# A four-batch transformer kernel: the gated experts of one batch inside the diagonal attention of the next

## The chip, the core and the metric

The kernel runs on one core of a Trainium2 chip. The metric is the device time of one execution in microseconds (us). The engines have short names in the profile: PE is TensorE (matmuls), with PEld for its weight loads; DVE is VectorE, ACT is ScalarE, POOL is GpSimd, and SP is SyncE, whose queue issues every DMA here. Each engine runs its own instructions in program order and waits on semaphores for the others. PSUM has eight banks of 512 f32 columns; in the code bank n is `ps[:, n, :]`, bank 6 is also `OB` and bank 7 `YB`.

## The reference, cut to what matters

```python
x = _layernorm(x + _L0_attn_ref(x, ...), axis=-1)              # stage A: 16 heads, 512 tokens
x = _layernorm(x + _L0_xattn_ref(x, ctx, ctx, ...), axis=-1)   # stage B: 77 context rows
x = _layernorm(x + _L0_ffn_ref(x, ...), axis=-1)               # stage C: 8 experts, top 2, gelu
x = _layernorm(x + _L1_attn_ref(x, ...), axis=-1)              # stage D: diagonal attention
x = _layernorm(x + _L1_xattn_ref(ctx, x, ...), axis=-1)        # stage E: 16 heads, 512 + 77 keys
x = _layernorm(x + _L1_ffn_ref(x, ...), axis=-1)               # stage F: the gated experts

def _L1_attn_ref(...):      # D
    A = softmax(scores, axis=2)
    diag = jnp.diagonal(A, axis1=2, axis2=3)
    out = diag[..., None] * V
    return out.reshape(n, l, hid) @ W_o + b_o

def _L1_ffn_ref(...):       # F
    idx = jnp.argmax(logits, axis=-1)
    h = jax.nn.silu(g) * u                       # g, u: gate and up product of each expert
    ye = jnp.einsum('ebh,ech->ebc', h, down)
    y = jnp.einsum('ebc,be->bc', ye, onehot)
    ys = jax.nn.silu(x_ @ w_gate_s.T) * (x_ @ w_up_s.T) @ w_down_s.T
    return (y + ys).reshape(b, t, c)
```

x has 4 batches of 512 tokens with 128 features. Batches don't depend on each other.

## The kernel before

The four batches are computed one after the other, each through the stages A to F. There is no scheduler: for every engine there is one block of code that lists its instructions in order, and hand-placed semaphores (dictionaries `att`, `B_`, `C_`, `D_`, `F_`, and `next_head` for work done ahead) tie them together. `past(signal)` gives what a semaphore has reached before this batch, from the table `PER_BATCH`. All matmuls stand on line 507 (`mm`), transposes on 529, 551, 620 and 784.

**Attention, stages A and E** (`attention`). The 16 heads go in 8 pairs. In the loop over pairs p, PE computes the scores of pair p (`score`), the products for the row maxima of pair p+1 (`max_tile`, banks 6 and 7; DVE reduces them on line 1167), the weighted values and sums of pair p-1 (`weigh`, `total`), and the query and key projections of pair p+2 (`project_k`, `project_q`, banks 5 and 4). `max_rows` transposes the maxima (line 620) before the next pair. The last two pairs, 6 and 7, have nothing further to project, and the last has no maxima to form. Then come the output products `project_chunk`; between the seventh and the eighth of them stand the value products of the next batch (`next_values`), and behind the eighth two projections of it (`next_projections`). SP loads the next batch's attention weights into `att_w` as soon as the last projection of E is done (line 403).

**Stage D** (`diagonal_attention`). Queries, keys and values are projected, queries and keys split in a high and a low part (ACT line 1020, DVE line 1317), written to DRAM scratch and read back in another layout, in four quarters (`qk0` to `qk3`). There are 64 score products of 512 columns each, four per step e. PE writes them into eight banks in turn; DVE takes the maxima of two banks at once (line 1325, 32 instructions of 1024 columns); ACT forms exponentials with their sums (line 1028); POOL masks the diagonal and folds it (lines 480, 483), DVE sums it (line 1330). The spread products, the output product and the norm follow.

**Stage F** (`swiglu_experts`). The normalised x is transposed into `key32`. For j in 0 to 17 (nine experts, two halves c each) PE computes gate and up products, ACT silu (line 1045), DVE the product with up (line 1355), and for every second j PE the down product and DVE `accumulate` (four instructions on line 1279, one for the last expert on 1282). Between them stand the projections of pair 1 and the maxima of pair 0 of the next batch. Norm 7 and the store of the output end the batch.

PE fills waits for norms with unused products (`stay_warm`).

## Time and profile before

| | us |
|---|---|
| median of 3 runs | 1969.65 |
| lowest, highest | 1967.15, 1973.51 |
| the profiled execution | 1968.39 |
| its span, from first to last instruction | 1967.0 |
| PE busy | 1682.9 (86%) |
| DVE busy | 1344.6 (68%) |
| ACT busy | 806.4 (41%) |
| POOL busy | 832.4 (42%) |

A batch takes about 478 us: the first score of stage A stands at 1010.16 us in the third batch and at 1488.1 in the fourth. The profile follows back the chain of work that ended last: PE has 67% of it, DVE 11%, ACT 8%, DMA 5%, POOL 3%. A timeline row gives start, duration, engine, line, operation, output and inputs, the count of merged instructions, and in brackets how long the engine was idle before and what released it. An f32 matmul is recorded as two rows (x2). PEclk is the granted TensorE clock as a share of 2.4 GHz, 0.50 being 1.2 GHz.

### The profile page before, as it was taken

To read this page: it belongs to the slowest core of one execution; us is meant where nothing else is said; L and a number is where in the kernel's file an instruction comes from. 1 tells how busy PE (TensorE), PEld (TensorE's weight loads), DVE (VectorE), ACT (ScalarE), POOL (GpSimd) and SP (SyncE) were. 2 spreads that over 40 slices of the span, in tenths; PEclk is the share of its full clock that TensorE was granted. 3 is DMA by queue.
4 is the path that set the end of the run, shared out by engine and by line. 5 is a ranking of instruction groups with operands and counts; after the bars stand their busy time and mean duration, and the time that the engine had idled before them with its cause. 6 is when DMAs were issued, how large, how long until landed. Compare 5 with 4: busy or idle time off the path is not lost.

```text
span 1967.0 us, 23991 instructions
## 1 busy us (share of the span) xinstructions
PE 1682.9 (86%) x9200; PEld 1002.3 (51%) x9200; DVE 1344.6 (68%) x2065; ACT 806.4 (41%) x1365; POOL 832.4 (42%) x526
## 2 busy tenths in 40 slices
PE   2998668999999757899999884799999988489988
PEld 1446536445545644544654573554555456264445
DVE  3795475785687657588469664768757966567855
ACT  3442272443254327244335343644424523544421
POOL 0554252662056226266125532636504543335640
PEclk9999867999999986899999996789999999679989
DMA  8000210010000110001000011000100001200000
GB/s 330 1 1 29 71 41 13 1 65 11 6 1 1 76 35 30 13 1 65 11 6 1 1 76 49 26 2 1 65 12 6 1 1 77 60 3 1 1 1 6
DMA packets 31936, 58.90 MB, mean 30 GB/s; under 512 B 19868, under 2 KB 25552, under 8 KB 29264
## 3 DMA queue, kind: packets, MB, share of 16 engines
q1 hardware_dynamic: 31824, 57.38, 8.2%
q8 instruction: 73, 1.20, 0.3%
q14 instruction: 39, 0.32, 0.1%
HBM read 45.84 MB, written 11.53 MB: 29 GB/s over the span
## 4 chain that ended last, share of the span: by engine, by line
PE 67%; DVE 11%; ACT 8%; DMA 5%; POOL 3%; issue 3%; SPq 1%; DVEq 0%; POOLq 0%; ACTq 0%
PE ps L507 63%; ACT arena L1028 5%; DMA k_scratch<-arena 3%; DMA arena_r<-k_scratch 2%; POOL rstd L418 1%; PE ps L620 1%; PE ps L784 1%; DVE minus_max L1167 1%; DVE over_sum L1175 1%; ACT arena L969 1%; DVE arena L1247 1%; DVE stats L1078 1%; POOL arena L480 1%; DVE negm L1244 1%; PE ps L529 1%
## 5 line engine op out<-in xcount | busy, mean ns | idle before, releaser
L433 POOL TENSOR_TENSOR arena<-arena 128x1024 f32<-128x1024 f32 x224 | 543.9, 2428 | 415.7 <-ACT arena L969 397.3
L507 PE MATMUL ps<-arena_r 64*128 64x512 f32 (+3 forms) x2744 | 539.5, 436 | 132.6 <-DMA arena_r<-k_scratch 106.9
L507 PEld LDWEIGHTS ps<-arena_r 64*128 64x128 f32 (+2 forms) x2744 | 277.5, 195 | 440.5 <-ACT arena L969 117.2
L969 ACT ACTIVATE arena<-ps 128x1024 f32<-128x1024 f32 (+1 forms) x288 | 295.0, 1024 | 382.6 <-PE ps L507 382.6
L1167 DVE TENSOR_REDUCE minus_max<-ps 128x2 f32<-128x1024 f32 x224 | 269.6, 1204 | 121.2 <-PE ps L507 121.1
L507 PE MATMUL ps<-arena 128*64 128x512 f32 (+1 forms) x1152 | 298.9, 616 | 0.0
L1175 DVE RECIPROCAL over_sum<-ps 128x256 f32<-128x256 f32 x128 | 221.5, 1741 | 98.0 <-PE ps L507 98.0
L418 POOL TENSOR_TENSOR rstd<-veps,neg_half 128x2 f32<-128x2 f32 (+1 forms) x60 | 40.8, 696 | 460.4 <-DVE veps L1089 460.4
L1325 DVE TENSOR_REDUCE negm<-ps 128x2 f32<-128x1024 f32 x128 | 148.9, 1210 | 88.5 <-PE ps L507 88.5
L1028 ACT ACTIVATE arena<-ps,negm 128x512 f32<-128x512 f32 x256 | 171.5, 750 | 88.7 <-DVE negm L1325 88.6
L480 POOL TENSOR_TENSOR arena<-arena,ident 128x512 f32<-128x512 f32 x64 | 81.5, 1273 | 141.3 <-ACT arena L1028 141.3
L507 PEld LDWEIGHTS ps<-arena 128*64 128x64 f32 (+1 forms) x1152 | 66.0, 137 | 120.4 <-issue 119.1
L507 PE MATMUL ps<-keyh,att_w 128*128 128x512 f32 (+1 forms) x312 | 117.7, 430 | 9.7 <-DVE keyl L1106 9.7
L507 PE MATMUL ps<-arena_r,lift 64*128 64x512 f32 (+1 forms) x576 | 121.5, 416 | 0.0
L1045 ACT ACTIVATE arena<-ps 128x512 f32<-128x512 f32 x72 | 43.0, 598 | 168.8 <-PE ps L507 168.8
L1355 DVE TENSOR_TENSOR arena<-ps,arena 128x512 f32<-128x512 f32 x72 | 49.8, 692 | 86.9 <-ACT arena L1045 86.9
L507 PE MATMUL ps<-w1C_h,wqB_h 128*128 128x512 f32 x420 | 102.7, 398 | 0.0
L1180 DVE TENSOR_TENSOR arena<-arena,over_sum 128x512 f32<-128x512 f32 x56 | 100.3, 1792 | 0.3
L507 PEld LDWEIGHTS ps<-w1C_h,wqB_h 128*128 128x128 f32 x420 | 78.0, 190 | 15.9
L507 PE MATMUL ps<-key,gateF 128*128 128x512 f32 x144 | 81.0, 646 | 3.1 <-DVE key L1102 3.1
L507 PEld LDWEIGHTS ps<-keyh,att_w 128*128 128x128 f32 x312 | 63.8, 216 | 37.3 <-issue 17.5
L507 PEld LDWEIGHTS ps<-downF,arena 128*128 128x128 f32 x576 | 69.3, 192 | 15.3 <-issue 14.6
(213 smaller groups left out, 2345.7 us busy)
## 6 DMA issues: line engine op xcount, KB each, us to landing
att_w<-w_scratch SPq DMA_DIRECT2D x7, 3072.0 KB, 10.4
arena_r<-q_scratch SPq DMA_DIRECT2D x16, 256.0 KB
arena_r<-k_scratch SPq DMA_DIRECT2D x32, 128.0 KB
w_scratch<-arena_r SPq DMA_DIRECT2D x1, 3072.0 KB, 11.9
w_scratch<-att_w SPq DMA_DIRECT2D x1, 3072.0 KB, 21.0
att_wo<-woA_dram SPq DMA_DIRECT2D x4, 512.0 KB, 3.3
att_wo<-woE_dram SPq DMA_DIRECT2D x4, 512.0 KB, 11.7
q_scratch<-arena SPq DMA_DIRECT2D x8, 192.0 KB, 2.8
```

The costliest lines, as they stand in the source:

```text
L418: nc.gpsimd.tensor_tensor(rstd[0:rows, t], veps[0:rows, t], neg_half[0:rows, t], ALU.pow).then_inc(rstd_ok, 1)
L433: nc.gpsimd.tensor_tensor(acc[p % 2][0:r], first[0:r], pt[(nk * p + k) % SLOTS][0:r], ALU.add).then_inc(s["padd"], 1)
L480: nc.gpsimd.tensor_tensor(dg[e % 2], v, ident[:, None, :].to_broadcast([P, 4, P]), ALU.mult).then_inc(D_["mask"], 1)
L507: return pe.matmul(out, lhsT, rhs, start=start, stop=stop, skip_group_check=True)
L969: nc.scalar.activation(pt[i % SLOTS][0:n].rearrange("p (hh t) -> p hh t", hh=2), ps[0:n, 0:2, :], ACT.Exp).then_inc(s["prob"], 1)
L1028: nc.scalar.activation(ex[e % 2][:, T * i:T * i + T], ps[:, 4 * (e % 2) + i, :], ACT.Exp, bias=negm[:, c:c + 1], accum_out=sums[:, c:c + 1 ...
L1045: nc.scalar.activation(silu[j % 2], ps[:, 2 * (j % 2), :], ACT.Silu).then_inc(s["silu"], 1)
L1167: v.tensor_reduce(minus_max[:, q, :, 0], ps[:, 6:8, :], AX, ALU.max, negate=True).then_inc(s["negmax"], 1)
L1175: v.reciprocal(over_sum[:, c], ps[:, 3, c]).then_inc(s["recip"], 1)
L1180: v.tensor_tensor(ZT[p], ZT[p], over_sum[:], ALU.mult).then_inc(s["norm"], 1)
L1325: v.tensor_reduce(negm[:, c:c + 2], ps[:, bank:bank + 2, :], AX, ALU.max, negate=True).then_inc(s["negmax"], 1)
L1355: v.tensor_tensor(ht[e % 2][:, c, :], ps[:, 2 * (j % 2) + 1, :], silu[j % 2], ALU.mult).then_inc(s["h"], 1)
```

## The change

1. **Stage F of batch b-1 runs in stages C and D of batch b.** The transpose stands in stage C behind expert 4 (`experts_xt`), the copy to `key32` on ACT behind gelu 5. Slots j = 0 to 3 run around the projections of D and the DRAM round trip. Slots 4 to 17 are spread over the 64 score products, at n = 0, 4, 9, 13, 18, 22, 27, 32, 36, 41, 45, 50, 54, 59. Gate, up and down have banks 5, 6 and 7. The final norm (`experts_stats`, `experts_norm`) stands at the end of D and before the start of E. Batch 0 has no such work; that of batch 3 runs alone at the end.
2. Silu is written as tanh: ACT computes tanh(g/2), DVE (1 + tanh) * g (`gated`), then 0.5 * that * up (`hidden`): two DVE instructions of 512 columns for one.
3. **Stage D has five score banks instead of eight**, and DVE takes the maxima of one bank at a time (64 instructions of 512 columns). Stage C has three banks for down products instead of four.
4. **The projections and maxima of the next batch's first two pairs** move from F and its start to the last two pairs of E (`next_projections`, `next_max`), the split of its x from pair 7 to pair 6 on DVE. At the end of E the next batch's stage A follows at once.
5. The residual and norm of stage E go to a new tile `x6`; the output is stored from it. The 22 `stay_warm` products before D fall away in batches with experts; 22 are added ahead of the last experts.

```diff
@@ tensor: stage D @@
+                if experts:
+                    pe.wait_ge(F_["x32"], past(F_["x32"]) + 1)
+                    gate(0, 5)
+                    up(0, 6)
+                    route(F_, "rF")
+                    pe.wait_ge(idx_ok, past(idx_ok) + 1)
+                transpose_x(b, 3, x0, 0 if experts else 22)
                 pe.wait_ge(xl_ok, past(xl_ok) + 3)
                 for i in range(3):
                     mm3(ps[:, i, :], cols(split_w["wD"], slice(P * i, P * i + P)), XT).then_inc(s["qkv"], 1)
-                for e in range(HEADS):
...
+                if experts:
+                    for j in range(1, EARLY):
+                        gate_beside(j)
+                        up_beside(j)
+                        if j >= 3 and j % 2 == 1:
+                            down_beside((j - 3) // 2)
+                pe.wait_ge(s["v"], past(s["v"]) + 1)
+                for n in range(TILES):
...
+                    if n >= 5:
+                        pe.wait_ge(s["prob"], past(s["prob"]) + n - 4)
+                    mm(ps[:, n % 5, :], ks[u % 2][:, e % 4, 4 * i:4 * i + 4, :].rearrange("p c t -> p (c t)"),
+                       qs[u % 2][:, :, TH * (e % 4):TH * (e % 4) + TH]).then_inc(s["score"], 1)
+                    if experts and n in SLOTS_F:
+                        gate_beside(EARLY + SLOTS_F.index(n))
+                    if experts and n - 1 in SLOTS_F:
+                        up_beside(EARLY + SLOTS_F.index(n - 1))
+                    if experts and n - 2 in SLOTS_F:
+                        j = EARLY + SLOTS_F.index(n - 2)
+                        if j % 2 == 1:
+                            down_beside((j - 3) // 2)
+                if experts:
+                    down_beside(EXP)
@@ tensor: new functions @@
+            def down(d, bank):
+                pe.wait_ge(F_["h"], past(F_["h"]) + 2 * d + 2)
...
+            def gate_beside(j):
+                pe.wait_ge(F_["gated"], past(F_["gated"]) + j)
+                gate(j, 5)
+            def up_beside(j):
+                pe.wait_ge(F_["h"], past(F_["h"]) + j)
+                up(j, 6)
+            def down_beside(d):
+                pe.wait_ge(F_["acc"], past(F_["acc"]) + d)
+                down(d, 7)
@@ scalar: stage D @@
+                if b:
+                    gate_tanh(0)
                 x_hi(b, 3)
+                if b:
+                    gate_tanh(1)
                 s = D_
                 for i, src in enumerate((qd, kd)):
                     act.wait_ge(s["qk32"], past(s["qk32"]) + i + 1)
                     nc.scalar.copy(qk_hl[2 * i].bitcast(F32R), src).then_inc(s["hi"], 1)
@@ vector: stage D @@
+                for n in range(TILES):
...
+                    v.tensor_reduce(negm[:, n:n + 1], ps[:, n % 5, :], AX, ALU.max, negate=True).then_inc(s["negmax"], 1)
+                    if experts and n - 2 in SLOTS_F:
+                        gated(EARLY + SLOTS_F.index(n - 2))
+                    if experts and n - 3 in SLOTS_F:
+                        hidden(EARLY + SLOTS_F.index(n - 3))
+                    if experts and n - 4 in SLOTS_F:
+                        j = EARLY + SLOTS_F.index(n - 4)
+                        if j % 2 == 1:
+                            add_expert((j - 3) // 2)
+                    if e >= 2 and i == 3:
+                        diagonal_sum(e - 2)
+                if experts:
+                    if SLOTS_F[-1] + 4 >= TILES:
+                        add_expert(EXP - 1)
+                    diagonal_sum(HEADS - 2)
+                    add_expert(EXP)
+                    experts_stats()
@@ tensor: last pairs of stage E @@
+                    elif begin_next:
+                        next_projections(p + 2 - PAIRS)
                     if ahead:
                         max_rows(p + 1)
+                    elif begin_next:
+                        pe.wait_ge(h["negmax"], past(h["negmax"]) + TT)
+                        pe.wait_ge(s["recip"], past(s["recip"]) + 2 * (PAIRS - 1))
+                        head_rows(h, 3)
```

The order on PE at the start of the score loop of stage D, second batch; `arena_r` products are scores, and [waits ...] names semaphores. Before:

```order
L507 MATMUL ps<-keyh,wD_l 128x512
L507 MATMUL ps<-arena_r 128x512 [waits v_D,qk0_D]
L507 MATMUL ps<-arena_r 128x512 x7
L507 MATMUL ps<-arena_r 128x512 [waits prob_D] x8
L507 MATMUL ps<-arena_r 128x512 [waits prob_D,qk1_D]
```

and in the changed kernel, from the last of the early slots:

```order
L527 MATMUL ps<-downF,arena 128x128 [waits h_F,acc_F]
L527 MATMUL ps<-downF,arena 128x128 x7
L527 MATMUL ps<-arena_r 128x512 [waits qk0_D,v_D]
L527 MATMUL ps<-key,gateF 128x512 [waits gated_F]
L527 MATMUL ps<-arena_r 128x512
L527 MATMUL ps<-key,upF 128x512 [waits h_F]
L527 MATMUL ps<-arena_r 128x512 x3
L527 MATMUL ps<-key,gateF 128x512 [waits gated_F]
L527 MATMUL ps<-arena_r 128x512 [waits prob_D]
L527 MATMUL ps<-key,upF 128x512 [waits h_F]
L527 MATMUL ps<-arena_r 128x512 [waits prob_D]
L527 MATMUL ps<-downF,arena 128x128 [waits h_F,acc_F]
```

Between the scores stand gate, up and down products, each with a wait of its own for DVE.

On DVE, in the same loop, before (two banks per maximum):

```order
L1325 TENSOR_REDUCE negm<-ps 128x2 [waits score_D] x6
L1330 TENSOR_REDUCE diag<-arena 128x4 [waits fold_D]
L1325 TENSOR_REDUCE negm<-ps 128x2 [waits score_D] x2
L1330 TENSOR_REDUCE diag<-arena 128x4 [waits fold_D]
L1325 TENSOR_REDUCE negm<-ps 128x2 [waits score_D] x2
```

and after, from the first score on (line 1448 is `gated`, 1458 `hidden`, 1414 `accumulate`):

```order
L1509 TENSOR_REDUCE negm<-ps 128x1 [waits score_D] x3
L1448 SCALAR_TENSOR_TENSOR arena<-arena,ps 128x512 [waits silu_F]
L1509 TENSOR_REDUCE negm<-ps 128x1 [waits score_D]
L1458 SCALAR_TENSOR_TENSOR arena<-arena,ps 128x512 [waits down_F,up_F,gated_F]
L1509 TENSOR_REDUCE negm<-ps 128x1 [waits score_D] x3
L1448 SCALAR_TENSOR_TENSOR arena<-arena,ps 128x512 [waits silu_F]
L1509 TENSOR_REDUCE negm<-ps 128x1 [waits score_D]
L1458 SCALAR_TENSOR_TENSOR arena<-arena,ps 128x512 [waits up_F,gated_F]
L1509 TENSOR_REDUCE negm<-ps 128x1 [waits score_D]
L1414 SCALAR_TENSOR_TENSOR x<-ps,comb,x 128x128 [waits acc_F,down_F]
L1414 SCALAR_TENSOR_TENSOR x<-ps,comb,x 128x128 x3
```

The maxima are halved in width, and the experts' arithmetic stands between them.

## Rows read from the trace of the kernel before

**Rows 1.** Busy time by stretch; columns as in the first line.

```profile
core 0: us, PE busy (x) PEld busy (x) DVE busy (x) ACT busy (x) POOL busy (x), PEclk, DMA share, GB/s
713.80:731.05 17.25, 0.00 (x1) 0.01 (x1) 2.09 (x4) 1.92 (x3) 0.00 (x0) 0.59 0.40 89
731.05:778.10 47.05, 33.45 (x64) 17.01 (x64) 40.94 (x49) 40.68 (x121) 31.07 (x34) 0.65 0.09 35
951.10:1010.16 59.06, 56.42 (x253) 34.61 (x252) 33.77 (x89) 16.14 (x25) 1.39 (x2) 0.97 0.03 9
641.00:654.00 13.00, 9.41 (x45) 7.43 (x45) 7.91 (x21) 0.59 (x1) 2.67 (x3) 1.00 0.01 1
```

**Rows 2.** Timeline of PE in stage D, second batch.

```profile
713.37 0.40 PE L507 MATMUL ps<-keyh,wD_l 128*128 128x512 f32 x1
731.05 3.85 PE L507 MATMUL ps<-arena_r 128*128 128x512 f32 x9 [17.28 <-DMA arena_r<-k_scratch]
...
745.66 5.92 PE L507 MATMUL ps<-arena_r 128*128 128x512 f32 x12 [6.08 <-DMA arena_r<-k_scratch]
```

**Rows 3.** Timeline of ACT in stage D.

```profile
713.20 1.32 ACT L1020 CAST arena<-arena 128x512 fp32r<-128x512 f32 x2 [2.56 <-DVE arena L1314]
...
735.57 0.69 ACT L1028 ACTIVATE arena<-ps,negm 128x512 f32<-128x512 f32 x1
...
736.23 0.70 ACT L1028 ACTIVATE arena<-ps,negm 128x512 f32<-128x512 f32 x1
```

**Rows 4.** Timeline of DVE in stage D.

```profile
754.80 2.34 DVE L1325 TENSOR_REDUCE negm<-ps 128x2 f32<-128x1024 f32 x2
757.06 0.41 DVE L1330 TENSOR_REDUCE diag<-arena 128x4 f32<-128x256 f32 x1
757.39 2.34 DVE L1325 TENSOR_REDUCE negm<-ps 128x2 f32<-128x1024 f32 x2
...
786.38 0.69 DVE L1387 TENSOR_TENSOR res<-ps,arena 128x512 f32<-128x512 f32 x1 [0.60 <-PE ps L507]
```

**Rows 5.** Timeline of PE at both ends of stage F.

```profile
950.02 1.05 PE L507 MATMUL ps<-att_wo,res 128*128 128x128 f32 x8
...
956.32 2.08 PE L507 MATMUL ps<-key,gateF 128*128 128x512 f32 x2 [0.78 <-DVE key L1102]
...
1010.16 0.97 PE L507 MATMUL ps<-arena_r 64*128 64x512 f32 x6
```

**Rows 6.** Timeline of DVE: ahead of stage B, then in stage F.

```profile
644.38 0.69 DVE L1372 SCALAR_TENSOR_TENSOR res<-x_in,ps 128x512 f32<-128x512 f32 x1 [1.25 <-PE ps L507]
...
972.36 0.69 DVE L1355 TENSOR_TENSOR arena<-ps,arena 128x512 f32<-128x512 f32 x1 [1.72 <-ACT arena L1045]
972.97 0.68 DVE L1111 TENSOR_TENSOR arena_r<-ps,arena_r 128x512 fp32r<-128x512 f32 x1
...
1927.50 1.13 DVE L1279 SCALAR_TENSOR_TENSOR res<-ps,comb,res 128x128 f32<-128x128 f32 x4 [0.46 <-PE ps L507]
...
1932.72 1.12 DVE L1279 SCALAR_TENSOR_TENSOR res<-ps,comb,res 128x128 f32<-128x128 f32 x4 [0.46 <-PE ps L507]
```

**Rows 7.** Timeline of PE in the last two pairs of stage E.

```profile
906.54 0.50 PE L507 MATMUL ps<-keyh,att_w 128*128 128x512 f32 x1
...
908.05 0.65 PE L620 MATMUL ps<-ident,minus_max 128*128 128x128 f32 x4
...
922.83 0.66 PE L620 MATMUL ps<-ident,minus_max 128*128 128x128 f32 x4 [1.42 <-DVE minus_max L1151]
...
935.18 5.62 PE L507 MATMUL ps<-att_wo,arena 128*128 128x128 f32 x48
```

**Rows 8.** Timeline of DVE in pair 6 of stage E.

```profile
913.38 1.23 DVE L1167 TENSOR_REDUCE minus_max<-ps 128x2 f32<-128x1024 f32 x1 [1.99 <-PE ps L507]
```

**Rows 9.** DMA of the next batch's attention weights, stage E.

```profile
L403 SPq DMA_DIRECT2D att_w<-w_scratch x1: 327/327/327, 908.2 to 908.2; - x1
...
DMA to landing us min/median/max: 9.9/9.9/9.9
```

More of the change, by code:

```diff
@@ L495, in _ @@
                 inverse_roots(b, 6)
-                inverse_roots(b, 7)
+            batch[0] = BATCH
+            expert_inverse_roots()
         @block.tensor
@@ L590, in attention @@
             def attention(b, stage, nk, beside=None):
-                s = att[stage]
+                s, h = att[stage], next_head
                 qk0, max0, row0 = BEGUN[stage]
+                begin_next = beside is not None and b + 1 < BATCH
                 def project_k(p):
@@ L723, in attention @@
                 project_chunk(NC - 2)
-                if beside is not None and b + 1 < BATCH:
+                if begin_next:
                     beside()
@@ L819, in gelu_experts, with experts_xt @@
                         ins.then_inc(s["down"], 1)
-            def diagonal_attention(b):
-                s = D_
+                    if b and e == 4:
+                        experts_xt()
+            def experts_xt():
+                if batch[0] < BATCH:
+                    pe.wait_ge(xn_ok, past(xn_ok))
+                for t in range(TT):
+                    if batch[0] == BATCH:
+                        pe.wait_ge(xn_ok, past(xn_ok) - TT + t + 1)
+                    ins = pe.transpose(OB[:, tok[t]], x6[:, t], ident[:])
+                ins.then_inc(F_["xt"], 1)
@@ new lines, in gate, with up @@
+            def gate(j, bank):
+                e, c = divmod(j, 2)
+                mm(ps[:, bank, :], plain_w["gateF"][:, e, P * c:P * c + P], key32[:, 0:T]).then_inc(F_["gate"], 1)
+            def up(j, bank):
+                e, c = divmod(j, 2)
+                mm(ps[:, bank, :], plain_w["upF"][:, e, P * c:P * c + P], key32[:, 0:T]).then_inc(F_["up"], 1)
+            def down(d, bank):
+                pe.wait_ge(F_["h"], past(F_["h"]) + 2 * d + 2)
+                for t in range(TT):
+                    for c in range(2):
+                        ins = mm(ps[:, bank, tok[t]], ht[d % 2][:, c, tok[t]], plain_w["downF"][:, d, c, :], start=c == 0, stop=c == 1)
+                ins.then_inc(F_["down"], 1)
```

426 lines of the change are left out of this document (250 added, 176 removed).

## The prediction

> **What bounds the kernel now.** I read the chain of waits first (most of it lies on PE), then cut one batch into stretches and asked in each which engine works and which waits [rows 1]. Three stretches of the second batch matter. From 713.8 to 731.05 us, the DRAM round trip of stage D, no engine does anything to speak of: PE sits idle 17.28 us for the keys [rows 2]. From 731.05 to 778.1, the score loop, DVE is busy 40.9 of 47.05 us and ACT 40.7, while PE, at a granted clock of 0.65, computes only 64 products. ACT sets the pace: its exponentials start every 0.66 us [rows 3], and 6.08 us of PE's waits there are again for DMA [rows 2]. From 951.1 to 1010.2, stage F, PE is busy 56.4 of 59.06 us and DVE 33.8, ACT 16.1 [rows 1]. So F is bound by PE, D by ACT and DVE with PE spare, and the round trip by nothing that computes. The change lays F over the other two. The question is what the sum costs on the engine that is then fullest.
>
> **Stage F leaves the path.** The last product of E in the second batch starts at 950.02, and the first score of the next stage A at 1010.16 [rows 5]. The last product group takes 0.84 until the next PE instruction, so A can follow at 950.86. That removes 1010.16 - 950.86 = 59.3 us at each of three boundaries. DVE's norm at this place stays: norm 6 after E now delays the first maxima of A as norm 7 did. F of the last batch remains; 22 unused products ahead of it cost about what the cold gates there gain (a gate at the lower clock is a row of 2.08 us [rows 5]), so I take 0 there.
>
> **The tail of E.** Pair 6 gains the projections of the next pair 0. Six such products take 908.05 - 906.54 = 1.51 us [rows 7]. They stand where PE idled 1.42 us for the maxima [rows 7], so they are nearly hidden. Their weights are issued at 908.2 and land 9.9 us later, at 918.1 [rows 9], before the place is reached (about 921.4). The split of x lies in DVE's gap of 1.99 us [rows 8]. In pair 7 nothing hides PE's additions: projections 1.5, four pairs of maxima products (an estimate of 0.33 each, from the 0.25 of one projection product and a pause), the transposes 0.6 (a row of 0.65 [rows 7]): 3.4. The output products start at 935.18 [rows 7], reuse the bank of the key projection, and now wait for its low part, two casts of ACT and two subtractions of DVE behind it, of which some 0.5 us shows. Sum: +3.9 (3.4 to 6).
>
> **Ahead of the score loop.** Stage C gets four transposes and one bank fewer; PE is ahead of DVE there, and I count +0.3. The order on ACT matters more: `gate_tanh(1)` stands ahead of the two casts that start the DRAM round trip, and gate 1 stands on PE behind the nine projection products, which end at 713.77 [rows 2]. A gate product takes 0.87 (two slots with their down product took 1932.72 - 1927.50 = 5.22 [rows 6]; by columns that is four gates or ups of 0.87 and a down of 1.74), the tanh about the 0.7 of an exponential [rows 3]; with hand-overs the casts begin at about 715.4 instead of 713.20 [rows 3]: +2.2. The whole DMA chain moves by that. Slots 1 to 3, the router and the first down product then fall in the 17.28 us of idle time (three gates and ups at 1.7, one down 1.7, seven DVE instructions of 0.6: under 11 us even in series). That cover is real and they cost nothing; without it they would cost those 11. Sum: +2.5.
>
> **The score loop.** I count DVE, which gets most. The maximum of two banks takes (757.06 - 754.80)/2 = 1.13 from start to start, one diagonal sum 0.33 [rows 4]. For 512 columns the loop before has no row. Half of 1.13 is 0.57; other instructions that read 512 columns of PSUM follow one another in 972.97 - 972.36 = 0.61 [rows 6]. I take 0.61, the same width. A scalar_tensor_tensor of this size has the same 0.69 duration as a tensor_tensor [rows 6]. So: 64 maxima x 0.61 = 39.0; 14 sums x 0.33 = 4.6 and three reciprocals, 0.5; 14 slots x 2 x 0.61 = 17.1; seven `accumulate` of 1.13 [rows 6] = 7.9. Together 69.1 us. ACT needs 64 x 0.66 + 14 x 0.7 = 52.0. PE at the higher clock: 7 x 5.22 + 64 x 0.22 = 50.6 (a score took 3.85/9 = 0.43 at 1.2 GHz [rows 2], half of that at 2.4). DVE becomes the bound, unless it is made to wait.
>
> It is made to wait in three places. (a) The first score comes at the lower clock: 731.05 is followed by the first maximum 1.25 later, as before, and with gate and up (twice 0.87, doubled) between the first scores DVE starves for some 2.0 more. (b) In slots with a down product PE must do score, gate, up (behind `hidden` of the slot before), score, down 1.74, score. Laid against DVE's own row of instructions, PE is late by about 0.8 us where slots are four tiles apart (three of seven) and 0.3 where five: 3.6. (c) The waits for the quarters of keys vanish: a quarter took 745.66 - 731.05 = 14.6 us to arrive [rows 2], and DVE now needs some 17 for its 16 tiles. Loop: 69.1 + 1.25 + 2.0 + 3.6 = 76.0, against 47.05: +29.0. Bounds: 70.4 if only (a)'s first term is left, 102.4 if PE stays at the lower clock (below). Behind the loop 8.3 us went by, from 778.1 to 786.38 [rows 1, 4], in which DVE waited for POOL; now the last down product, the last `accumulate` and the statistics stand there, by my count 8.2: no change.
>
> The VectorE page of the Trainium skill (VectorE: DVE Perf Modes, section on the TRN2 errata) speaks against halving the tiles: each instruction pays a fixed cost, which it measures at about 150 cycles of 0.96 GHz. An estimate by that is 0.69 us for a 512-column maximum and 5 us more in each loop, which would give 1914 in place of the forecast. The rows show the 0.69 as duration but 0.61 from start to start [rows 6].
>
> **The sum.** Per boundary -59.3 + 3.9 + 2.5 + 29.0 = -23.9; three of them -71.7. Batch 0 has no experts but has the narrow maxima: 64 x (0.61 - 0.565) = 2.9, partly within its DMA waits: +1.5. Total -70.2, on the profiled execution's 1968.39: 1898.2. The median is 1.3 higher, so **1899 us**.
>
> **Rivals.**
> *The clock falls back in the loop.* Before, this loop ran at 0.65 on average, and PE was busy 33.5 of 47.05 us only because its products were slow [rows 1]. At 1.2 GHz two slots cost 9.1 x 0.43 + 2 x 5.22 = 14.4 us instead of DVE's 9.9, PE is the bound. For two of seven such pairs: +9 per boundary, 1926; for four, 1953. For it: PE comes out of an idle stretch, and DVE's waits leave it many short pauses. Against: the load is now 50.6 of 76 us at full clock, 67%, and in the stretch 641 to 654 the clock was 1.00 with PE busy 9.4 of 13 us [rows 1]; and a slow PE is a fully busy one. The page TensorE: Matmul & The Clock Gate of the Trainium skill (section on psum-queue depth-cycling) describes just this: a loop that cycles through PSUM banks with small pauses, whose clock swings and whose throughput suffers.
> *It never leaves 1.2 GHz* (the case on the other side): 7 x 14.4 + 3.6 for the last down product, 1.8 of it more than counted, gives 102.4, that is +26.4 per boundary. -23.9 + 26.4 = +2.5, three times and batch 0: 1977, slower. It decides from a loop of about 99.5 us on.
> *The experts aren't hidden*: each of 14 slots costs its own chain gate, tanh, `gated`, `hidden` with up and down between, 3.6 us, on top of the tiles' 47: loop 97, 1962. Against: the code puts two to three maxima between a slot's steps, so the chain has time.
> *No stalls*: places (a) and (b) cost nothing but 1.25: 5.6 less per boundary, 1882.
>
> **Chances.** Forecast (1888 to 1915) 0.64; clock partly down (1915 to 1955) 0.16; no stalls (1876 to 1888) 0.13; not hidden 0.04; never at full clock 0.03. The range 1880 to 1940 leaves out the two last and the outer parts of the second and third, together under 0.2. A difference under 0.3% (5.9 us) could not be told from none. Faster 0.95 (all of the first three and half of the fourth), same 0.02, slower 0.03.
>
> **What would show it.** The first score of the third batch's A stands right behind E's last product, and a batch takes about 454 us instead of 478. In the score loop: DVE busy above 90% in 76 us, maxima of 0.69, clock near 1.00 after the first 3 us, PE's waits on DVE and none on DMA. The casts of D 2.2 us later relative to the projections. One table load for exp and tanh per batch ahead of the loop. I am wrong if PE is the fully busy engine in the loop at 0.50, if the loop needs more than 80 us, or if A starts late because heads of pair 1 aren't ready.

## The result and the profile after

| | before | changed |
|---|---|---|
| median | 1971.44 us (4 runs) | 1902.13 us (4 runs) |
| lowest, highest | 1967.15, 1973.51 | 1899.39, 1903.20 |
| profiled execution, its span | 1968.39, 1967.0 | 1903.07, 1901.8 |
| granted clock, mean | 0.917 | 0.939 |

The ratio is 0.9655, 95% interval [0.9639, 0.9671]: 3.45% faster. The forecast was 1899, so the time is right to 3 us; its terms are less right than that.

I cut one period of both traces at the same four events, from the first score of D in the second batch to that in the third:

| stretch | before | changed | difference | predicted |
|---|---|---|---|---|
| first score to the residual of D | 55.33 | 86.12 | +30.8 | +29.0 |
| residual of D to the first product of the next C | 382.45 | 325.76 | -56.7 | -55.4 |
| that product to the first cast in D | 22.63 | 27.31 | +4.7 | +2.5 |
| first cast to the first score | 17.87 | 18.19 | +0.3 | 0 |
| whole period | 478.28 | 457.38 | -20.9 | -23.9 |

The events are these rows of VectorE, TensorE and ScalarE of the changed kernel, the first three of the second batch (start, duration, engine, line, operation, in brackets the idle time before and what ended it; before, these stood at 786.38, 731.05 and 713.20 [rows 2 to 4]), the fourth the first product of the next C, with the same row of the kernel before under it:

```profile
762.81 0.69 DVE L1570 TENSOR_TENSOR res<-ps,arena 128x512 f32<-128x512 f32 x1 [0.60 <-PE ps L527]
...
658.64 1.13 ACT L1134 CAST arena<-arena 128x512 fp32r<-128x512 f32 x2
...
676.69 0.77 PE L527 MATMUL ps<-arena_r 128*128 128x512 f32 x1 [8.19 <-DMA arena_r<-k_scratch]
...
1088.57 0.50 PE L527 MATMUL ps<-keyh,w1C_h 128*128 128x512 f32 x1 [0.32 <-DVE keyl L1229]
...
1168.83 0.50 PE L507 MATMUL ps<-keyh,w1C_h 128*128 128x512 f32 x1 [0.32 <-DVE keyl L1106]
```

Over all three boundaries the four stretches changed by 91.2, -168.2, +14.6 and +1.3 us, together -61.1. Batch 0 gave 0.9 and the end 3.2, in all -65.2, against -65.3 in the profiled executions. The 5 us missing from the predicted -70.2 are thus: casts later than thought (7.1), first score to residual longer (4.2), round trip (1.3), less what came back in E, batch 0 and the last F (7.6). The medians differ by 69.3 us and not by 65.3, because the profiled execution of the kernel before is 3 us shorter than its median; the stretches speak of the two profiled executions alone.

**The tail of E and the start of A.** TensorE, end of E in the second batch, answering to [rows 5] and [rows 7]:

```profile
927.91 1.06 PE L527 MATMUL ps<-att_wo,res 128*128 128x128 f32 x8
928.90 0.96 PE L527 MATMUL ps<-arena_r 64*128 64x512 f32 x6
```

The first score of A (928.90) stands right behind E's last output products (927.91). From the first score of pair 6 to this place went 882.54 to 928.90 = 46.36 us; before, from 908.63 to 950.86, 42.23. The tail grew by 4.1 where 3.9 were predicted. Pair 6 takes 14.81 us against 14.78: the projections added there are hidden.

**Ahead of the loop.** TensorE and ScalarE in stage D, second batch. Before, the first projection product started at 711.41 and the ninth 1.96 us later [rows 2: 713.37], each 0.23 after the last. The first row below is of the kernel before, the others are of the changed one:

```profile
711.41 0.50 PE L507 MATMUL ps<-keyh,wD_h 128*128 128x512 f32 x1 [1.40 <-DVE keyl L1106]
...
652.62 0.79 PE L527 MATMUL ps<-keyh,wD_h 128*128 128x512 f32 x1 [1.40 <-DVE keyl L1229]
653.21 0.63 PE L527 MATMUL ps<-keyl,wD_h 128*128 128x512 f32 x1
...
656.20 0.63 PE L527 MATMUL ps<-keyh,wD_l 128*128 128x512 f32 x1
656.62 1.49 PE L527 MATMUL ps<-key,gateF 128*128 128x512 f32 x2
```

```profile
658.15 0.60 ACT L1090 ACTIVATE arena<-ps 128x512 f32<-128x512 f32 x1 [6.31 <-PE ps L527]
658.64 1.13 ACT L1134 CAST arena<-arena 128x512 fp32r<-128x512 f32 x2
...
666.51 1.28 ACT L1143 ACT_TABLE_LOAD   x1
```

The products now start 0.43 apart, 3.6 us from first to last: they run at 1.2 GHz. The changed kernel dropped the 22 unused products ahead of this place, and TensorE idles 1.49 and 1.40 us around the transposes. Then gate 1 (656.62), the tanh (658.15) and only then the casts. The one table load stands ahead of the loop, as predicted.

**The score loop.** Busy time by stretch (length, busy us of PE, its weight loads, DVE, ACT, POOL, granted clock, DMA share, GB/s), of the changed kernel, answering to the loop in [rows 1]:

```profile
676.69:754.62 77.93, 62.36 (x232) 36.25 (x232) 68.19 (x137) 54.31 (x142) 33.74 (x36) 0.93 0.06 21
...
676.70:685.00 8.30, 7.39 (x15) 3.63 (x15) 4.69 (x8) 3.90 (x10) 0.53 (x1) 0.71 0.10 31
685.00:694.00 9.00, 6.72 (x32) 4.27 (x30) 7.87 (x16) 6.57 (x18) 3.58 (x5) 1.00 0.09 36
694.00:700.00 6.00, 5.84 (x24) 4.10 (x23) 3.69 (x8) 3.49 (x9) 3.11 (x3) 0.72 0.04 8
700.00:705.00 5.00, 3.09 (x10) 1.30 (x8) 5.00 (x12) 3.18 (x8) 0.77 (x2) 1.00 0.12 52
705.00:710.00 5.00, 4.48 (x12) 2.55 (x13) 3.85 (x8) 3.80 (x11) 2.35 (x3) 0.66 0.10 43
710.00:720.00 10.00, 8.04 (x33) 4.64 (x33) 9.26 (x20) 6.49 (x17) 4.96 (x7) 1.00 0.05 15
720.00:750.00 30.00, 24.88 (x103) 14.29 (x102) 29.36 (x61) 23.20 (x61) 16.43 (x18) 1.00 0.03 14
```

From 720 on VectorE is full (29.36 of 30 us) at a clock of 1.00. Ahead of that it loses time in three pieces, and in each the clock is down (a fall, from here on): 676.7 to 685, 694 to 700, 705 to 710. VectorE's waits there:

```profile
677.49 0.69 DVE L1509 TENSOR_REDUCE negm<-ps 128x1 f32<-128x512 f32 x1 [7.83 <-PE ps L527]
679.63 0.69 DVE L1509 TENSOR_REDUCE negm<-ps 128x1 f32<-128x512 f32 x1 [1.44 <-PE ps L527]
681.70 0.69 DVE L1509 TENSOR_REDUCE negm<-ps 128x1 f32<-128x512 f32 x1 [1.38 <-PE ps L527]
...
697.01 0.69 DVE L1509 TENSOR_REDUCE negm<-ps 128x1 f32<-128x512 f32 x1 [1.10 <-PE ps L527]
...
699.83 0.69 DVE L1509 TENSOR_REDUCE negm<-ps 128x1 f32<-128x512 f32 x1 [1.21 <-PE ps L527]
...
708.05 0.69 DVE L1509 TENSOR_REDUCE negm<-ps 128x1 f32<-128x512 f32 x1 [0.80 <-PE ps L527]
...
753.51 1.11 DVE L1414 SCALAR_TENSOR_TENSOR x<-ps,comb,x 128x128 f32<-128x128 f32 x4
```

The loop ends with the accumulate at 753.51 + 1.11 = 754.62, 77.93 us after the first score. 0.80 go by before the first maximum and 8.8 in thirteen waits after it (those of 0.15 us and more). What is left, 68.3 us, is VectorE's work, predicted as 69.1. Up to the last maximum it is busy 66.5 of 76.2 us, 87%, where the prediction looked for more than 90%. TensorE waits for no quarter of the keys in this loop. What it did just before the two later falls:

```profile
693.25 1.12 PE L527 MATMUL ps<-key,gateF 128*128 128x512 f32 x2 [2.28 <-DVE arena L1448]
693.81 0.80 PE L527 MATMUL ps<-arena_r 128*128 128x512 f32 x1
694.77 1.78 PE L527 MATMUL ps<-key,upF 128*128 128x512 f32 x2 [0.16 <-DVE arena L1458]
...
705.52 2.07 PE L527 MATMUL ps<-key,gateF 128*128 128x512 f32 x2 [2.43 <-DVE arena L1448]
```

A product pair that took 1.12 takes 1.78 and 2.07 behind pauses of 2.28 and 2.43 us, in which TensorE was ahead and waited for `gated`. Behind later pauses of 1.45, 1.35 and 1.78 us it stayed at 1.12.

So the theory for the experiments was: VectorE's sum bounds the loop, and what is lost on top, there and ahead of it, is TensorE's clock falling behind pauses. Rivals: TensorE is late in slots with a down product at any clock (my prediction's place b), the order on ScalarE alone delays the casts, and the falls are chance.

### The profile page after: what moved, and what is told of

It is laid out like the page before. It is cut to its first block, busy times and chain, and to the rows that moved or that the text cites. A ratio compares the mean times of both kernels' runs of the same rounds, so it can differ in the third digit from the quotient of the medians.

```text
span 1901.8 us, 24131 instructions
## 1 busy us (share of the span) xinstructions
PE 1647.9 (87%) x9156; PEld 979.3 (51%) x9156; DVE 1374.2 (72%) x2243; ACT 808.6 (43%) x1363; POOL 832.9 (44%) x526
## 4 chain that ended last, share of the span: by engine, by line
PE 67%; DVE 16%; DMA 4%; ACT 4%; issue 3%; POOL 1%; SPq 1%; DVEq 0%; ACTq 0%; POOLq 0%
PE ps L527 64%; DMA arena_r<-k_scratch 3%; DVE negm L1509 3%; PE ps L641 1%; PE ps L830 1%; ACT arena L1143 1%; DMA k_scratch<-arena 1%; DVE arena L1458 1%; POOL rstd L428 1%; DVE arena L1382 1%; DVE x L1414 1%; DVE over_sum L1299 1%; DVE stats L1184 1%; DVE minus_max L1291 1%; DVE arena L1448 1%
## 5 line engine op out<-in xcount | busy, mean ns | idle before, releaser
L527 PE MATMUL ps<-arena_r 64*128 64x512 f32 (+3 forms) x2744 | 550.4, 434 | 64.3 <-DMA arena_r<-k_scratch 47.5
L527 PEld LDWEIGHTS ps<-arena_r 64*128 64x128 f32 (+2 forms) x2744 | 261.8, 189 | 357.2 <-issue 160.1
L1509 DVE TENSOR_REDUCE negm<-ps 128x1 f32<-128x512 f32 x256 | 165.6, 679 | 68.5 <-PE ps L527 68.5
L428 POOL TENSOR_TENSOR rstd<-veps,neg_half 128x2 f32<-128x2 f32 (+1 forms) x52 | 35.3, 694 | 237.5 <-DVE veps L1193 237.5
L527 PE MATMUL ps<-key,gateF 128*128 128x512 f32 x144 | 87.4, 692 | 43.7 <-DVE arena L1448 43.1
L527 PE MATMUL ps<-w1C_h,wqB_h 128*128 128x512 f32 x376 | 94.2, 404 | 0.0
L527 PE MATMUL ps<-key,upF 128*128 128x512 f32 x144 | 84.8, 674 | 1.6 <-DVE arena L1458 1.4
L527 PEld LDWEIGHTS ps<-downF,arena 128*128 128x128 f32 x576 | 72.3, 198 | 22.1 <-issue 11.3
L527 PE MATMUL ps<-downF,arena 128*128 128x128 f32 x576 | 72.6, 281 | 8.3 <-DVE x L1414 8.3
L527 PEld LDWEIGHTS ps<-w1C_h,wqB_h 128*128 128x128 f32 x376 | 71.3, 194 | 14.9
```

The lines of the kernel that those rows point to most:

```text
L428: nc.gpsimd.tensor_tensor(rstd[0:rows, t], veps[0:rows, t], neg_half[0:rows, t], ALU.pow).then_inc(rstd_ok, 1)
L527: return pe.matmul(out, lhsT, rhs, start=start, stop=stop, skip_group_check=True)
L1509: v.tensor_reduce(negm[:, n:n + 1], ps[:, n % 5, :], AX, ALU.max, negate=True).then_inc(s["negmax"], 1)
```

## The experiments

Three lengths of a stretch are those of the second, third and fourth batch; of the stretch from D's residual to the next C, those into these batches, and in the changed kernel these are 325.9, 325.8 and 328.3 us. Ratios are to the kernel before, on the same chip; the changed kernel has 0.9655.

**Six unused products ahead of D's transposes.**

```diff
                     route(F_, "rF")
+                    stay_warm(6)
                     pe.wait_ge(idx_ok, past(idx_ok) + 1)
```

> The changed kernel (1902.1 us) with six unused products on TensorE between the router of the experts and the transposes of stage D, in batches 1 to 3; nothing else. They fill the 1.49 us in which TensorE waits there for the norm. Theory, dropping the 22 unused products let the clock fall to 1.2 GHz: the nine projection products of D, 4.0 us long in the changed kernel (652.62 to 656.62), take 2.4 again at a granted clock of 1.00, the casts that start the DRAM round trip come 1.6 us earlier relative to the last accumulate of stage C, three times: about 1897. Rival, only the tanh ahead of the casts counts and the projections are hidden: below 0.5 us per batch, 1901 to 1902.5.

Measured: 1900.92 us, ratio 0.9662 [0.9648, 0.9675]. Its TensorE, second batch:

```profile
656.09 0.50 PE L527 MATMUL ps<-keyh,wD_h 128*128 128x512 f32 x1 [1.40 <-DVE keyl L1230]
656.43 0.40 PE L527 MATMUL ps<-keyl,wD_h 128*128 128x512 f32 x1
...
658.05 0.39 PE L527 MATMUL ps<-keyh,wD_l 128*128 128x512 f32 x1
658.28 1.02 PE L527 MATMUL ps<-key,gateF 128*128 128x512 f32 x2
```

Full clock again. From C's first product to the casts go 25.4, 24.9, 24.9 us instead of 27.3, 27.3, 27.9: 1.9 to 3.1 less, as projections, gate and transposes all gain. The whole time doesn't show it: the ratio is the same. The stretch from D's residual to the next C took 328.6, 325.8 and 328.4, so some of it was lost at places that this edit doesn't touch. The mechanism is shown; what it is worth in the whole time isn't.

**Casts ahead of the tanh.**

```diff
                 x_hi(b, 3)
-                if b:
-                    gate_tanh(1)
...
-                    for j in range(2, EARLY):
+                    for j in range(1, EARLY):
                         gate_tanh(j)
```

> The changed kernel (1902.1 us) with the tanh of slot 1 on ScalarE behind the two casts of stage D instead of ahead of them; nothing else. Theory of the prediction, the order on ScalarE holds back the casts (658.64 in the changed kernel, while the first input was written at 655.05): the casts start about 2.3 us earlier, the whole DRAM round trip moves with them, and nothing is lost behind since slots 1 to 3 lie in the round trip: three times 2.3, about 1895. Rival, the round trip doesn't start with the casts but with the clearing of the key buffer or another queue: the casts move and the first score doesn't, 1902.

Measured: 1893.80 us, ratio 0.9611 [0.9598, 0.9625]. C's first product to the first cast: 23.7 in all batches; cast to first score 18.7, 18.8, 18.5. The first score comes 2.9, 3.0 and 4.4 us earlier relative to C. The round trip moves with the casts, as predicted, and the edit is worth more than the 2.3 expected.

**Warm start of the loop.**

```diff
                 pe.wait_ge(s["v"], past(s["v"]) + 1)
+                if experts:
+                    stay_warm(28)
                 for n in range(TILES):
```

> The changed kernel (1902.1 us) with 28 unused products on TensorE at the end of the DRAM round trip, just ahead of the first score, in batches 1 to 3; at 0.24 us each they fill 6.6 of the 8.19 us in which TensorE waits for the keys. Theory, VectorE starves at the start of the score loop (idle 1.44 and 1.38 us before its second and third maximum) because scores, gate and up run at 1.2 GHz behind an idle stretch: both waits fall under 0.5 us, the granted clock is 1.00 from the first score, 3 us less per batch, about 1893. Rival, these waits are the chain from score to maximum to exponential that any start has: less than 1 us per batch, 1899 to 1902.

Measured: 1904.38 us, ratio 0.9662 [0.9645, 0.9680]: no gain. But first score to last maximum took 72.3, 72.1, 72.4 us instead of 76.2, 76.2, 76.0. Other stretches were longer in this run: from the last maximum to the residual went 11.6, 11.6, 9.9 instead of 9.9 in all, and from a residual to the next C 331.0, 328.5, 328.5. The 331.0 follow batch 0, ahead of every product that this edit adds, so its 5.1 us are chance. The end of the second batch's loop, by stretch in this run:

```profile
750.00:757.00 7.00, 4.32 (x24) 2.85 (x22) 6.84 (x16) 5.61 (x15) 3.99 (x5) 0.96 0.00 0
757.00:767.00 10.00, 9.79 (x58) 9.56 (x59) 5.29 (x24) 0.00 (x0) 3.37 (x4) 0.69 0.01 2
767.00:772.00 5.00, 5.00 (x24) 4.07 (x23) 4.33 (x21) 0.00 (x0) 1.37 (x2) 1.00 0.00 0
```

TensorE pauses 2.77 us there, ahead of the last down product, as it does in the changed kernel, and this time the clock fell there. Whether the warm start brought this on stays open: in the run with the warm projections, too, one loop of three had a fall at this pause (11.6 us from last maximum to residual). What is shown is that the loop gains 4 us and that falls elsewhere can hide such a gain.

**Filling the pauses, first try.**

```diff
                     if experts and n in SLOTS_F:
-                        gate_beside(EARLY + SLOTS_F.index(n))
+                        j = EARLY + SLOTS_F.index(n)
+                        if j % 2 == 0:
+                            pe.wait_ge(F_["acc"], past(F_["acc"]) + (j - 2) // 2)
+                            stay_warm(6, 7)
+                        gate_beside(j)
```

> The changed kernel (1902.1 us) with six unused products (1.4 us at 2.4 GHz) into the bank of the down products ahead of each gate product of an even slot inside the score loop, where TensorE waits for VectorE (2.28 us before 693.25, 2.43 before 705.52 in the second batch); nothing else. Theory A, the clock falls at 694.8 and 705.5 because TensorE paused over 2 us just before, and VectorE's waits there (1.10, 1.21, 0.80, 0.35 and 0.74 us, 4.2 together) are those slow products: the granted clock stays at 1.00 between 690 and 710, the waits go, three times 4.2, about 1889.5. Theory B, that of the prediction, TensorE is late in slots with a down product whatever its clock: the waits stay and the added products make them no shorter, 1902 to 1910.

Measured: 1980.52 us, ratio 1.0056 [1.0042, 1.0069], outside both theories. The bank of the down products forces a wait that I had taken for free. TensorE and then VectorE:

```profile
697.35 2.93 PE L527 MATMUL ps<-w1C_h,wqB_h 128*128 128x512 f32 x6 [2.54 <-DVE x L1418]
```

```profile
701.67 0.69 DVE L1513 TENSOR_REDUCE negm<-ps 128x1 f32<-128x512 f32 x1 [3.77 <-PE ps L527]
```

The accumulate stands four maxima behind its slot on VectorE, and TensorE runs up to five scores ahead. Waiting for it takes all of that lead: no score is ready when VectorE comes back, 3.77 us. The loop takes 99.4 us to the last maximum. This says nothing on theory A or B; it puts 23 us a loop on the lead over five banks, as that lead is what the wait takes away.

**Filling the pauses without a wait.** The same edit with the bank of the next score, free by then:

```diff
+                        if j % 2 == 0 and n >= 4:
+                            pe.wait_ge(s["prob"], past(s["prob"]) + n - 3)
+                            stay_warm(6, (n + 1) % 5)
```

> The changed kernel (1902.1 us) with six unused products (1.4 us at 2.4 GHz) ahead of each gate product of an even slot in the score loop, this time into the bank of the next score, whose exponential is done by then, so that TensorE waits for nothing new; 9.9 us of TensorE work more per loop. Theory A, the clock falls behind the two pauses of 2.3 and 2.4 us: with the pauses filled it stays at 1.00 from 690 to 710, VectorE's 4.2 us of waits go, three times: about 1889.5, and the loop gets shorter although TensorE has more to do. Theory B, TensorE is short of time in slots with a down product: 1.4 us more in front of them shows, the loop grows by some 3 to 7 us, 1911 to 1923. Theory C, the loop is VectorE's alone and the two cold pieces are chance: within 2 us of 1902.

Measured: 1904.03 us (1896.70 to 1906.01), ratio 0.9647 [0.9623, 0.9671]. The loop by stretch, its first score at 680.10:

```profile
685.00:694.00 9.00, 8.14 (x38) 5.55 (x37) 7.85 (x16) 5.71 (x15) 3.28 (x3) 0.99 0.13 55
694.00:700.00 6.00, 4.72 (x18) 2.34 (x17) 5.62 (x11) 4.57 (x13) 2.72 (x3) 1.00 0.01 3
700.00:705.00 5.00, 5.00 (x28) 3.83 (x26) 4.59 (x11) 2.97 (x9) 2.03 (x2) 1.00 0.10 33
705.00:710.00 5.00, 3.80 (x14) 1.83 (x13) 5.00 (x11) 4.26 (x12) 1.99 (x2) 1.00 0.12 52
```

The condition n >= 4 leaves out the slot at n = 0, so the edit adds 36 products a loop and not 42: at 0.23 us from start to start 8.3 us, not the 9.9 of the expectation. The two falls are gone, and the loop is shorter with 8.3 us more work on TensorE: 73.2, 73.2, 73.1 us to the last maximum instead of 76.2, 76.2, 76.0. Theory B falls: 1.4 us more work in front of the down products shows nowhere. Theory A holds in mechanism and is 3.0 a loop rather than 4.2. The median doesn't show it, and the profiled execution is the shortest of the five (1895.4 of span), so the evidence is the stretches.

Theory C, chance, can be weighed. Five runs have the loop's code unchanged (the changed kernel, the two edits ahead of the loop, and the runs without the last unused products and with warm starts of E and A, both below), 15 loops in all. Twelve had two falls behind the start and took 75.8 to 76.3 us, one had one and took 73.8, and two had none, with the same pauses in their code, and took 73.2. So a fall at such a pause is likely and not certain, and the two falls, not the pauses, are the 3.0 us: loops without a fall take 73.2 whether the pauses are filled or not.

**One more maximum per slot.**

```diff
+                    if experts and n in SLOTS_F:
+                        m = TILES * b + n
+                        v.tensor_reduce(unused[:, m:m + 1], ps[:, n % 5, :], AX, ALU.max, negate=True)
                     v.tensor_reduce(negm[:, n:n + 1], ps[:, n % 5, :], AX, ALU.max, negate=True).then_inc(s["negmax"], 1)
```

> The changed kernel (1902.1 us) with one maximum more in each of the 14 slots of the score loop, of the same scores into a column that nobody reads; nothing else. Theory of the prediction, VectorE bounds the loop and each of its instructions costs 0.60 us from start to start: 14 x 0.60 = 8.4 us per batch, 25 in all, 1927. Rival, the experts' own chain from gate to tanh to the two products to the next gate sets the slots, and VectorE's instructions hide in it: under 5 us in all, 1902 to 1907. If the pauses that it makes on TensorE let the clock fall more often it is more than 1930.

Measured: 1926.84 us, ratio 0.9758 [0.9733, 0.9783]; against 0.9655 that is 20 us. Per loop 80.5 us to the last maximum, 4.3 more, where 8.4 of work were added: VectorE's waits after the first maximum fell from 8.8 to 4.7 us. So about half of the added work went into VectorE's waits and the other half made the loop longer, while TensorE, given 8.3 us more, made it no longer. VectorE sets the pace, except where it waits, at the start of the loop and at the falls, one of which did not come in its old place in this run. The expectation of 8.4 us a loop left that out; its 1927 was met by the median, and the ratio and the trace (19.0 us of span) say some 20 and not 25. One fall of this run came behind a pause of 1.45 us (clock down from 728.8 to 732.2). The other 0.9 us a loop come ahead of the last down product (VectorE waits 2.36 us there instead of 1.49), and 2 in one batch's E and A.

**No unused products ahead of the last experts.**

```diff
-            stay_warm(22)
             experts_xt()
```

> The changed kernel (1902.1 us) without the 22 unused products on TensorE ahead of the last experts, which stand alone behind stage E of the last batch; nothing else. Theory, these products keep the clock at 2.4 GHz for the first gate products of that stage and are themselves hidden behind the norm: without them the transposes come at the same time and the first gates take twice as long, 1.5 to 2 us more, about 1904. Rival, the prediction's, that they cost what they gain: 1902.

Measured: 1908.22 us, ratio 0.9661 [0.9637, 0.9686], not to be told from 0.9655. The trace tells: from the last residual of D to the last row go 220.6 us with this edit and 218.6 without. TensorE, first with the edit, then the changed kernel:

```profile
1849.64 2.07 PE L527 MATMUL ps<-key,gateF 128*128 128x512 f32 x2 [0.68 <-ACT key L1093]
1851.51 1.91 PE L527 MATMUL ps<-key,upF 128*128 128x512 f32 x2
```

```profile
1840.90 5.28 PE L527 MATMUL ps<-w1C_h,wqB_h 128*128 128x512 f32 x22
1846.02 0.60 PE L875 MATMUL ps<-ident,x 128*128 128x128 f32 x4
1847.29 1.13 PE L527 MATMUL ps<-key,gateF 128*128 128x512 f32 x2 [0.67 <-ACT key L1094]
```

From the first gate to the end go 57.3 us in this run and 54.5 in every other run with these products, so the clock at the first gates is worth 2.8 us. But the products push the first gate back: it stands 5.6 us behind the start of E's last output product without them, 6.4 with them in the changed kernel, and 7.1 to 8.3 in six of the other runs, in two of which (8.3) nothing is left of the gain. The 2.0 us are what the changed kernel gained, not what the products always give.

**Combined, with two slots moved ahead.** The edits for the projections and the casts, `SLOTS_F` for 12 slots instead of 14 (slots 4 and 5 ahead of the loop, in the wait for the keys), and ten unused products in bank 4 ahead of the last down product.

```diff
-        SLOTS_F = [TILES * k // (2 * EXP - 2) for k in range(2 * EXP - 2)]
+        SLOTS_F = [TILES * k // (2 * EXP - 4) for k in range(2 * EXP - 4)]
```

> The changed kernel (1902.1 us) with four edits together: six unused products ahead of the transposes of stage D (27.3 to 24.9 us from the first product of stage C to the casts in the run that had this alone), the tanh of slot 1 behind the casts (27.3 to 23.7 alone), two more slots (4 and 5) ahead of the score loop, in the 8.19 us in which TensorE waits for the keys, and ten unused products in TensorE's wait of 2.77 us ahead of the last down product. By the theory that the loop is VectorE's: the casts come at about 22.8, 4.5 us earlier; the loop loses two slots and one accumulate, 4 x 0.60 + 1.03 = 3.4 us, and some 2 us of the cold start because TensorE is not idle ahead of it: 9 to 10 us per batch, 1872 to 1876. Rival, the two slots push the first score back by what they save in the loop: 1882 to 1888.

Measured: 1872.12 us, ratio 0.9486 [0.9462, 0.9510]. C's first product to the casts 23.4, 22.9, 22.9, the old 22.6 nearly; first score to last maximum 69.3, 69.9, 71.2; last maximum to residual 8.3 instead of 9.9. The gains add up, and the two slots don't delay the first score. Falls remain in the loop of the second batch (clock 0.87 and 0.84 between 710 and 722, 0.92 from 730 to 740), though the pauses of TensorE just ahead of them are no longer than 1.2 us.

**Warm starts of E and A.**

```diff
                 ctx_maxes(s, 0)
+                stay_warm(7)
...
                     score(p, 1)
+                    if stage == "A" and b and p == 0:
+                        stay_warm(7, 2)
```

> The changed kernel (1902.1 us) with seven unused products at two places per batch: at the start of stage E, where TensorE waits 1.91 us for the minimum over all keys, and in the first pair of stage A (batches 1 to 3), where it waits 1.84 us for a maximum. Both pauses are followed by products of double length in the changed kernel (granted clock 0.66 in 793 to 798 us); runs of otherwise equal code differed by 2.7 us per batch there (325.8 or 328.5 us from the residual of stage D to the next stage C). Theory, these are chance falls of the clock behind the pauses: the stretch from D's residual to the next C becomes 323 to 325 us in all batches, 2 to 4 us less per batch, 1890 to 1896. Rival, the pauses only delay and the slow products are hidden behind ScalarE's exponentials: 1900 to 1903.

Measured: 1893.65 us, ratio 0.9609 [0.9585, 0.9633]. From D's residual to the next C: 324.9, 322.9, 324.5 instead of 325.9, 325.8, 328.3. Of the 9.6 us by which the profiled execution is shorter than that of the changed kernel, 7.7 lie in these stretches and 3.0 in one loop in which the clock happened not to fall. The pauses stand in the kernel before too (1.91 and 2.00 us there); they are not the change's doing, but the falls that come and go behind them are as large as the gain of one other edit.

**All pauses filled.** The combined kernel with five unused products at the even slots and seven at the starts of E and A.

> The combined kernel with the two slots moved ahead (1872.1 us; its loop took 69.3, 69.9 and 71.2 us to the last maximum), with five unused products ahead of the gate of each even slot in the loop, in the bank of the next score, and seven at the starts of stages E and A. Theory that each fall of the clock follows a pause of TensorE: the loops take 67 to 68 us in all three batches, the stretch from D's residual to the next C 323 to 325: 1872 - 3 x 2.5 - 3 x 2.5, about 1857. Rival, that the falls come at fixed distances whatever TensorE does: they move elsewhere and the time is 1868 to 1874.

Measured: 1858.43 us, ratio 0.9418 [0.9392, 0.9445]. First score to last maximum 67.0 in all three batches, and the clock in the loop of the second:

```profile
674.47:684.00 9.53, 8.86 (x38) 5.81 (x39) 7.82 (x13) 6.86 (x19) 2.37 (x3) 1.00 0.11 33
684.00:694.00 10.00, 8.78 (x39) 5.53 (x37) 9.80 (x20) 8.12 (x23) 5.46 (x6) 1.00 0.12 43
694.00:704.00 10.00, 8.47 (x33) 4.92 (x32) 9.86 (x22) 7.52 (x23) 5.43 (x7) 1.00 0.08 34
704.00:714.00 10.00, 8.78 (x32) 4.88 (x31) 9.65 (x20) 7.41 (x21) 4.84 (x6) 1.00 0.10 35
714.00:724.00 10.00, 8.63 (x39) 5.73 (x38) 9.74 (x21) 7.96 (x22) 6.09 (x8) 1.00 0.05 20
724.00:741.48 17.48, 15.65 (x71) 10.30 (x69) 16.99 (x36) 13.81 (x37) 9.67 (x11) 1.00 0.01 1
```

No fall is left in the loop, and VectorE is 97 to 99% busy behind the first 10 us. The stretch to the next C took 324.8, 326.9 and 326.8, though, so outside the loop falls still come (clock 0.90 from 749.8 to 800): the expectation is met by 1858 against 1857, with more from the loop and less from E and A.

**Four more slots ahead.**

```diff
-        SLOTS_F = [TILES * k // (2 * EXP - 4) for k in range(2 * EXP - 4)]
+        SLOTS_F = [TILES * k // (2 * EXP - 6) for k in range(2 * EXP - 6)]
```

> The kernel with no pauses, but with four instead of two more slots (4 to 7) ahead of the score loop. They need about 6 us more in front, of which some 3 lie behind the arrival of the keys; the loop has four VectorE products and one accumulate less, 3.4 us. If VectorE's sum decides, the first maximum comes 3 us later and the loop is 3.4 us shorter: the same time within 2 us. If the slots ahead run slower than in the loop because each is a chain by itself (2.84 us from gate to gate), it is 3 to 6 us slower.

Measured: 1855.17 us, ratio 0.9422 [0.9395, 0.9449], the same. Cast to first score 21.8 instead of 18.1 to 18.3, the loop to the last maximum 65.9, 64.9, 65.0 instead of 67.0, and 0.6 less behind it: 1 to 2 us more in sum, which the stretches from D's residual to the next C hide (324.9, 323.0, 322.9). VectorE's work is only moved. The clock in the loops is 0.92, 0.95 and 0.95 here, although the even slots have the same five products: two or three falls a loop, behind pauses none of which is longer than 0.7 us. So the fillers that left no fall in the loops of the run before don't do it at every spacing of the slots. These two are the fastest versions found, 5.8% below the kernel before and 2.5% below the changed one (0.9418 / 0.9655 = 0.9754).

## Why the prediction was right, and where it wasn't

- **F leaves the path, A follows at once.** Right: from D's residual to the next C 56.7 us went for 55.4, and the tail of E grew by 4.1 for 3.9. This is by the trace alone; no run took the tail apart, and where the 1.3 more came from stays open (the same stretch differs by 2.7 us between batches of one run).
- **Ahead of the loop, +2.5.** This is the term that failed: +4.7. The order on ScalarE was seen and well priced: with the clock up (the run with the warm projections) it and stage C together cost 24.9 - 22.6 = 2.3 us where 2.5 stood. The cold projections were missed. The sum has no term for the 22 dropped products ahead of D: it takes the nine projections to end as before and the gate behind them at 0.87. What the 22 had bought was the clock of nine projection products and a gate, 2.4 us. I had weighed exactly this for the last F and not here. The two costs don't simply add: the slow projections count mostly because the casts wait for the gate behind them. Putting the casts first alone takes back 3.6 of the period's 4.7, the warm projections alone 2.4, both together 4.4.
- **VectorE's sum in the loop, 69.1.** Right: 68.3, at 0.60 from start to start for 512 columns. It bounds the loop, as one more maximum per slot showed. The estimate from the VectorE page of the Trainium skill (VectorE: DVE Perf Modes, TRN2 errata), 0.69 each, matches the duration of 0.68 to 0.69 here and not the spacing; for a chain of instructions the spacing is what adds up.
- **(a) cold start, 1.25 + 2.0.** Seen as 0.80 before the first maximum, then 1.44, 1.38, 0.26 and 0.74: 4.6 in all for 3.25. Warming TensorE beforehand took 4 us from the loop.
- **(b) TensorE late in down slots at full clock, 3.6.** Wrong in its cause, near in its size. At full clock TensorE isn't late: from 720 to 750 VectorE waits 0.6 us in all. The loss is at the two falls, 4.2 us of VectorE's waits, of which 3.0 are gone in loops without a fall. That is the rival "the clock falls back", which I gave 0.16 and priced at 9 us for two of seven pairs of slots: that the clock falls was right and the price wrong: each fall cost 1.5 us and not 4.5, since it covers one slot with a down product and not a pair. The forecast stood because 3.6 us for a loss that didn't exist covered one that did; that is luck. The section on psum-queue depth-cycling of the Trainium skill (TensorE: Matmul & The Clock Gate) describes this case, a loop over PSUM banks whose short pauses make the clock swing; the trace agrees (0.72 and 0.66 between stretches of 1.00).
- **(c) no waits for the quarters.** Right.
- **Behind the loop, 8.2.** Right: 754.62 to 762.81 is 8.2.
- **Batch 0, +1.5.** Sized too high: first score to residual took 56.7 for 56.1, +0.6, so halved tiles alone cost next to nothing there. Up to that residual the batch even gained 0.9, as its stages A and B were 1.4 shorter; over the runs their length varies by 2 us, so that is chance.
- **Last F, 0.** The changed kernel gained 2.0 us by the unused products; in two other runs with them the gain was nothing, as I had taken it. The stretch from the last residual to the end is 3.2 shorter than before.

The total was near in part by luck, as errors cancelled: 12.6 us too optimistic ahead of and in D, 7.6 us too cautious in E, batch 0 and the last F. Of these, some 2 us each in E, batch 0 and the last F are no more than what such stretches differ by between runs.

## What to carry to other kernels

When a change drops or moves filler work, look at what runs behind it and not only at what hid it: the filler's worth lies in the next products' clock. When work of one engine is laid beside another's, cost the engine that fills up by start-to-start times of the same shape, then list every pause that the other engine will get: the pause itself cost nothing here, the slow products behind each of two took 1.5 us. And a filler goes only where its output is already free: a wait on an accumulate four tiles back, once in each of seven slots a loop, cost 78 us. An edit worth 0.1 to 0.4% is read stretch by stretch and against several loops of unchanged code, as the falls that come and go are as large.

## What the runs showed of the hardware

- More work made TensorE's loop shorter: 8.3 us of unused products in the pauses took 3.0 us off each loop, the same as in the two unfilled loops in which the clock did not fall.
- The length of a single pause does not tell whether the clock falls. The same pause of 2.77 us ahead of the last down product left the clock at 1.00 in the changed kernel and came with 0.69 in the run with the warm start; pauses of 2.28 and 2.43 us passed in two of 15 loops; a fall came behind 1.45 us in the run with one more maximum, and in the run with four more slots ahead falls came behind pauses none of which was longer than 0.7 us. What decides stays open. With the fillers of the run with all pauses filled, three loops of three had none.
- VectorE's 512-column maximum of PSUM starts 0.60 us after the instruction before it though it lasts 0.68 to 0.69; 8.4 us of such work per loop made the loop 4.3 us longer and took 4.1 off VectorE's waits.
